# Context combinations on VectorE, and a new order of the work on all engines, in a Fourier-attention and expert kernel

## The edit

The contexts of batches 1 to 3 are combined on VectorE and no longer on GpSimd. The scaling of the biases at frequency zero (`dc_biases`) goes from VectorE to ScalarE, and `correlate` waits for it. The second chunk of x's third spectrum is put between the first pair's head sums. `correlations(1)` stands directly behind `head_sums(3)`, both ahead of `output_spectrum(0)`. `turn_tokens(3)` and `logits(3)` stand ahead of the first experts, and `router(1)`, `ranks(1)`, `slots(1)` follow earlier. The lists of VectorE and ScalarE are reordered with it. The core of the diff:

```diff
 # GpSimd
             weights_low(0)
-            context(pool, 1)
-            context(pool, 2)
             weights_low(1)
-            context(pool, 3)
...
             convolve(0)
+            add_bias(3)
+            convolve(1)
             correlate(3)
-            convolve(1)
-            add_bias(3)
 # ScalarE
+            def dc_biases():
+
+                act.wait_ge(s["small_in"], 16)
+                act.mul(dc[:, :, :, :].rearrange("p k c r -> p (k c r)"), dc_raw, float(L)).then_inc(s["dc_ok"], 1)
...
             normalise_x(0)
+            dc_biases()
...
-            x_spectrum(2)
+            act.copy(eb_sb[:, :], eb_raw).then_inc(s["ebhi_ok"], 1)
+            exponentials(0)
             k_out(2)
             picks()
-            exponentials(0)
...
+            exponentials(1)
             y_out(0)
-            exponentials(1)
             y_out(1)
+            weights_out(1)
             tokens_out(0)
...
+            tokens_out(3)
+            log_root(3, "var2_ok", "ln2_ok", "rs2_ok")
             blocks_norm(0, 0)
 # VectorE
-            dc_biases()
             x_combinations(0)
+            context(dve, 1)
             x_statistics(1)
             x_roots(1)
+            c_low(1)
             x_combinations(1)
-            c_low(1)
+            correlate(0)
+            context(dve, 2)
             x_statistics(2)
             x_roots(2)
-            correlate(0)
+            context(dve, 3)
+            correlate(1)
+            c_low(2)
             x_combinations(2)
+            c_low(3)
             x_statistics(3)
             x_roots(3)
-            correlate(1)
-            c_low(2)
-            x_combinations(3)
-            c_low(3)
...
+            x_combinations(3)
+            split_biases()
             rank(0)
             weight_combinations(0)
             correlate(2)
             weights_low(0)
             convolve(0)
-            split_biases()
+            convolve(1)
             correlate(3)
-            convolve(1)
             correlation_spectra(1)
             rank(1)
+            weight_combinations(1)
             residual(0)
-            weight_combinations(1)
+            weights_low(1)
+            convolve(2)
+            residual(1)
             token_variances(0)
-            residual(1)
-            weights_low(1)
+            token_variances(1)
             token_roots(0)
-            token_variances(1)
             token_roots(1)
-            convolve(2)
+            convolve(3)
             router(0)
-            convolve(3)
             slots(0)
...
+            token_roots(3)
+            router(1)
             blocks_final(0, 0)
-            token_roots(3)
-            blocks_final(0, 1)
-            router(1)
-            blocks_final(0, 2)
             slots(1)
             probabilities(1)
+            blocks_final(0, 1)
+            blocks_final(0, 2)
 # TensorE
-            x_spectrum(2)
+            x_spectrum(2, (0,))
             router_means()
             head_sums(0)
+            x_spectrum(2, (1,))
             head_sums(1)
             correlations(0)
             k_spectrum(2)
+            q_spectrum(2)
             turn_weights(0)
-            q_spectrum(2)
...
+            head_sums(3)
+            correlations(1)
             output_spectrum(0)
-            head_sums(3)
             back_to_time(0)
-            correlations(1)
+            turn_weights(1)
             output_spectrum(1)
+            weight_spectrum(1)
             turn_tokens(0)
-            turn_weights(1)
+            spread_weights(2)
             back_to_time(1)
-            weight_spectrum(1)
             logits(0)
-            spread_weights(2)
             turn_tokens(1)
+            output_spectrum(2)
             logits(1)
+            spread_weights(3)
+            back_to_time(2)
             ranks(0)
-            spread_weights(3)
-            output_spectrum(2)
-            back_to_time(2)
             output_spectrum(3)
             turn_tokens(2)
             back_to_time(3)
             logits(2)
+            turn_tokens(3)
+            logits(3)
             first = experts_of_blocks(0)
             turn_blocks(0, 0)
             turn_blocks(0, 1)
             experts(0, 0, first)
-            turn_tokens(3)
+            ranks(1)
             turn_blocks(0, 2)
             experts(0, 1, first)
-            logits(3)
```

More of the change, by code:

```diff
@@ L521, in _ @@
             k_out(0)
+            x_spectrum(0)
             log_root(1, "var_ok", "ln_ok", "rs_ok")
-            x_spectrum(0)
             normalise_x(1)
             c_spectrum(1)
+            x_spectrum(1)
+            k_out(1)
             log_root(2, "var_ok", "ln_ok", "rs_ok")
             normalise_x(2)
[L528 to L531, removed]
             c_spectrum(2)
@@ L534, in _ @@
             c_spectrum(3)
+            x_spectrum(2)
+            log_root(3, "var_ok", "ln_ok", "rs_ok")
+            normalise_x(3)
             gate()
             output_bias()
-            x_spectrum(2)
+            act.copy(eb_sb[:, :], eb_raw).then_inc(s["ebhi_ok"], 1)
+            exponentials(0)
             k_out(2)
             picks()
-            exponentials(0)
-            act.copy(eb_sb[:, :], eb_raw).then_inc(s["ebhi_ok"], 1)
             tables_out()
@@ L548, in _ @@
             v_out(3)
+            exponentials(1)
             y_out(0)
-            exponentials(1)
             y_out(1)
+            weights_out(1)
             tokens_out(0)
             log_root(0, "var2_ok", "ln2_ok", "rs2_ok")
-            weights_out(1)
             tokens_out(1)
             log_root(1, "var2_ok", "ln2_ok", "rs2_ok")
+            y_out(2)
             router(0)
-            y_out(2)
+            y_out(3)
+            tokens_out(2)
             log_root(2, "var2_ok", "ln2_ok", "rs2_ok")
-            tokens_out(2)
-            y_out(3)
+            tokens_out(3)
+            log_root(3, "var2_ok", "ln2_ok", "rs2_ok")
             blocks_norm(0, 0)
             blocks_norm(0, 1)
+            blocks_out(0, 0)
             blocks_norm(0, 2)
-            blocks_out(0, 0)
-            log_root(3, "var2_ok", "ln2_ok", "rs2_ok")
-            tokens_out(3)
             blocks_out(0, 1)
+            router(1)
             blocks_norm(0, 3)
             blocks_out(0, 2)
-            router(1)
             for k in range(3, PAIRS):
@@ L639, in correlate @@
             def correlate(b):
+                dve.wait_ge(s["dc_ok"], 1)
                 wait(dve, "prod_ok", b - 1)
@@ L714, in split_biases @@
                 dve.scalar_tensor_tensor(eb_sb[:, :], f32(eb_sb[:, :]), parts[:, 0:1], eb_lo, ALU.mult, ALU.add).then_inc(s["eb_ok"], 1)
[L716 to L720, removed]
             def router_weights():
@@ L885, in _ @@
             token_variances(2)
+            token_roots(2)
             residual(3)
-            token_roots(2)
             token_variances(3)
+            token_roots(3)
+            router(1)
             blocks_final(0, 0)
-            token_roots(3)
-            blocks_final(0, 1)
-            router(1)
-            blocks_final(0, 2)
             slots(1)
             probabilities(1)
+            blocks_final(0, 1)
+            blocks_final(0, 2)
             for k in range(3, PAIRS):
@@ L929, in project, with x_spectrum @@
                 mm.then_inc(s[done], 1)
-            def x_spectrum(b):
+            def x_spectrum(b, chunks=range(C)):
                 wait(pe, "xc_ok", b)
-                for c in range(C):
+                for c in chunks:
                     wait(pe, "xf_ok", b - 1, c + 1)
@@ L1168, in _ @@
             experts(0, 0, first)
-            turn_tokens(3)
+            ranks(1)
             turn_blocks(0, 2)
             experts(0, 1, first)
-            logits(3)
             turn_blocks(0, 3)
             experts(0, 2, first)
-            ranks(1)
             for k in range(3, PAIRS):
```

## The program it belongs to

```python
# attention, queries = layernorm(x), keys = values = ctx
q, k, v = queries @ Wq.T + bq, keys @ Wk.T + bk, values @ Wv.T + bv      # 16 heads of 16
corr = irfft(rfft(q) * conj(rfft(k)), n=L, axis=1).mean(axis=-1)         # per head
weights, delays = top_k(corr, 6)
w = softmax(weights)
out = sum_over_delays(w * v_shifted_by_delay) @ Wo.T + bo
x = x + tanh(g_xattn) * out
# experts
n = layernorm(x)
probs = softmax(n @ router_w.T + router_b)
y = (n @ expert_w[argmax(probs)].T + expert_b[argmax(probs)]) * max(probs)
x = x + tanh(g_ffn) * y
```

## Baseline

| what | before |
|---|---|
| median of 3 runs | 233.43 us (233.27 to 236.66) |
| the profiled execution's own time | 233.97 us |
| its span | 232.1 us |
| PE busy | 182.0 us (78%) |
| DVE busy | 121.2 us (52%) |
| ACT busy | 71.7 us (31%) |
| POOL busy | 89.8 us (39%) |

### Profiler output for the unedited kernel

How to read it: one execution, slowest core, us unless ns; L and a number is a source line. 1 busy time by engine, 2 the same in 40 slices (tenths; PEclk the granted TensorE clock), 3 DMA queues, 4 the chain that set the end, 5 groups by cost and what they waited for, 6 DMA issues and landing times. The chain is left out here.

```text
span 232.1 us, 2691 instructions
## 1 busy us (share of the span) xinstructions
PE 182.0 (78%) x876; PEld 142.7 (61%) x876; DVE 121.2 (52%) x331; ACT 71.7 (31%) x157; POOL 89.8 (39%) x89
## 2 busy tenths in 40 slices
PE   8964997979949999999399669973679980189950
PEld 8934774869236667884287648863569960078840
DVE  2599689892156299003767769826025930004330
ACT  2350507377051422310221102041553610466200
POOL 0279254164300735600000113670033177777772
PEclk9997999999799999999978556998589997559996
DMA  6998930006999000000000000126501023962321
GB/s 224 358 310 269 329 165 0 0 0 166 181 137 208 0 3 0 0 0 3 1 0 0 0 0 0 66 99 205 163 30 63 0 102 106 319 231 90 113 107 52
DMA packets 23309, 23.80 MB, mean 103 GB/s; under 512 B 5088, under 2 KB 20960, under 8 KB 23040
## 3 DMA queue, kind: packets, MB, share of 16 engines
q1 hardware_dynamic: 21088, 17.57, 27.9%
q0 software_dynamic: 2208, 6.07, 7.2%
HBM read 13.57 MB, written 10.06 MB: 102 GB/s over the span
## 5 line engine op out<-in xcount | busy, mean ns | idle before, releaser
L1108 PE MATMUL bank<-ew_raw,m 128*128 x120 | 33.2, 408 | 0.0
L1089 PE MATMUL bank<-small,x_f 128*128 128x128 f32 x60 | 11.2, 315 | 19.7 <-ACT x_f L503 14.7
L1108 PEld LDWEIGHTS bank<-ew_raw,m 128*128 128x128 f32 x120 | 22.6, 208 | 2.6
L337 POOL TENSOR_TENSOR vprod<-cc 128x512 f32<-128x512 f32 x4 | 6.5, 1615 | 45.3 <-DVE cc L637 45.3
L363 POOL DMA_INDIRECT out_dram<-early x15 | 14.4, 961 | 21.4 <-DVE early L835 17.5
L1089 PEld LDWEIGHTS bank<-small,x_f 128*128 128x128 f32 x60 | 8.0, 161 | 22.3 <-issue 21.1
L350 POOL DMA_INDIRECT sorted_x<-x_rows,index x16 | 15.5, 971 | 14.8 <-issue 10.7
L835 DVE SCALAR_TENSOR_TENSOR v_sb<-bank,v_sb 128x256 f32<-128x256 f32 x15 | 6.6, 480 | 26.7 <-PE bank L1108 26.6
L327 POOL TENSOR_TENSOR prod<-m 128x512 f32<-128x512 f32 x4 | 5.5, 1374 | 30.8 <-DVE m L637 30.8
L1029 PE MATMUL bank<-w_raw,vprod 128*128 128x256 f32 x64 | 17.3, 432 | 0.0
L1039 PE MATMUL bank<-ctx_sb,inv 128*128 128x256 f32 x64 | 15.5, 398 | 1.4 <-ACT ctx_sb L465 1.4
(11 more groups left out here) (168 smaller groups left out, 386.4 us busy)
## 6 DMA issues: line engine op xcount, KB each, us to landing
sorted_x<-zero SPq DMA_DIRECT2D x4, 960.0 KB, 11.6
ctx_sb<-ctx_dram SPq DMA_DIRECT2D x4, 512.0 KB, 6.3
x_rows<-x_dram SPq DMA_DIRECT2D x4, 512.0 KB, 8.5
ew_raw<-ew_dram SPq DMA_DIRECT2D x1, 2048.0 KB, 9.0
early<-sorted_x SPq DMA_DIRECT2D x3, 520.0 KB, 4.7
v_sb<-sorted_x SPq DMA_DIRECT2D x3, 520.0 KB, 5.6
inv<-inv_table_dram SPq DMA_DIRECT2D x1, 1024.0 KB, 9.1
w_raw<-wqk_dram SPq DMA_DIRECT2D x1, 512.0 KB, 7.3
```

Of the source, the lines that this page charges most:

```text
L1089: mm = nc.tensor.transpose(block_ps[:, (n % 2 * C + c) * P:(n % 2 * C + c + 1) * P], normed[:, k % SLOTS, (n % 2 * C + c) * P:(n % 2 * C + ...
L1108: mm = matmul(ps, halves[k % SLOTS][:, (n % 2 * C + c) * P:(n % 2 * C + c + 1) * P], w, start=False, stop=(c == C - 1))
```

## Forecast, written ahead of the run

No single engine but the long chain through TensorE, VectorE and GpSimd was taken to bound the kernel; start 4, middle 2 and tail 8 sum to 14 us, 233.4 to about 219.5 us, range 212 to 229.

## Measured

Faster: a run takes 5.3% less time than it did.

The changed kernel takes 221.86 us (median of 4 runs, 221.59 to 222.57), where the kernel before took 233.86 us beside it: a ratio of 0.947, 95% interval 0.939 to 0.955. That is 12.0 us less, against 14 forecast.

What follows compares the result with a forecast made beforehand.

Steps and rivals of the forecast that it cites:

- the last part of the change: Tail: with batch 3's router and slots ahead, the second scatter starts 8 us sooner, at about 177; most comes through.
- The start: First x combination: contexts on VectorE and dc off it nearly end TensorE's 4.49 us wait; counted as 4 us.
- the middle: Later pair's correlation behind its head sums: about 4 us sooner, TensorE stalls some 2 us for GpSimd's product; 2 us gained.
- The strongest way to the other side: VectorE's 6.6 us more delays batches 2 and 3, plus stall and late logits; tail's 8 us eaten, near 234 us.

## Review

### Why the prediction was right, and where it was not

The forecast was 219.5 us, in a range of 212 to 229; the kernel took 221.9, 12.0 us less than before.

**The main cause is the last part of the change: the transposes, logits and router of batch 3 ahead of the first experts.** Put back alone in the changed kernel, it cost 7.7 us (229.58 against 221.87 us); put alone into the kernel before, it gained 7.9 us (228.12 against 236.06). In the traces GpSimd's last output block moved by 8.1 and by 6.4 us with it. All the other parts together, without this one, brought 6.5 us (229.58 against 236.06), and 4.0 at the last output block. The changed kernel was timed on another chip than the runs it is compared with here, but for the one on the bias split, so these sizes are good to about 2 us. The forecast said 8 us for this part, by the mechanism that the traces show: batch 3's logits no longer stand behind the first experts on TensorE, so the second scatter of sorted tokens waits only for the first four blocks' outputs (idle 0.30 us ahead of it, where it was 6.47), and GpSimd, which goes almost without a gap from there to the end, ends the kernel sooner by about as much. The scatters' starts came 29.9 us apart instead of 38.4.

The size of the 8 us had some luck in it. The forecast put the end of the first four outputs at about 177 us, but in the trace of the kernel before it lies at 178.3, the 6.47 us of idle time ahead of 184.80; the wait alone was worth 6.2 us. The other 2.4 us of the 8.5 it had no term for: with batch 3's work done before the first experts and no longer between them, the outputs of these experts came sooner behind the first scatter. With this part put back they came late again, the first of them 24.7 us behind the scatter and not 22.9.

**The start was mis-sized, and its wait misread.** The forecast gave 4 us to the contexts on VectorE and the dc scaling off it, from TensorE's wait of 4.49 us for the first x combination. With the contexts alone back on GpSimd the kernel took 229.0 us, 7.1 more. But that wait stayed away in that run too: TensorE began the first x spectrum at 15.8 us, as in the changed kernel. Before, a VectorE instruction of 12 elements for the dc biases took 1.30 us ahead of that combination, while GpSimd worked on a context; without it VectorE's combination ran at 0.42 us an instruction and GpSimd's stretched to 3.06. That the dc scaling made this difference is read from the traces; it was not put back alone. What the contexts on GpSimd cost is found later, in six VectorE instructions for batch 1: 6.33 us instead of 1.37. The dc scaling and the new orders, without the contexts on VectorE, brought 5.8 us at the first correlation product (35.0 to 29.2 us), and the contexts 3.6 more. At the first scatter nothing was left of the 5.8 without the contexts (148.8 us, 146.4 before), so the 4.5 us gained there in the changed kernel hang on them.

**The step that failed is the middle: "I count 2 us" for the correlation directly behind its head sums.** It costs 4.2 us: with head sums and correlation put back among the output spectrum and the inverse transform of batch 0 the kernel took 217.65 us. The forecast saw a stall of some 2 us for GpSimd's product and set it against a correlation 4 us sooner. The stall was 2.48 us, and behind it TensorE ran at a granted clock of 0.56, so the correlation took 6.27 us instead of 3.62. Those 2.48 us, a second wait of 0.59 and the 2.65 us of the slow clock together are 5.7 us of TensorE. The maxima came 2.0 us sooner than in the run with the old place, of which 1.5 were there already at the first pair's maxima, and what hangs on TensorE's later work, the spread weights, 3.4 us later.

**A loss that the forecast did not see at all:** the split of the expert biases was put ahead of the first pair's maxima. Put back alone, the kernel took 217.45 us, 4.4 less. It held the maxima back by 5.4 us, most of the 6.9 us by which the 9.4 us gained at the first correlation product shrank to 2.5 at the first maxima.

So the sum was near for a mixed reason: 8.5 us between the scatters, where 8 were forecast and 6.2 of them by the wait that was named, and 4.5 at the first scatter where 6 were forecast, made of larger gains and two losses of over 4 us each. The effects of single parts, taken against the changed kernel, need not add up: two of about 7 us gained and two of about 4 us lost make 6.2 us, and the whole change 12.0. What the remaining new orders bring was not measured by itself, and whether the two losses could both be had back in one kernel was not tried.

The strongest way to the other side, VectorE too full for the contexts of batches 2 and 3, did not come about. VectorE was busy 120.5 us, 121.2 before. With the three contexts alone back on GpSimd it was busy 119.1 us, so 6.6 us of contexts made it busy only 1.4 us longer: the rest it got back from instructions that no longer shared their time with GpSimd's.

### What to carry to other kernels

- Ask of a late stage what its last release waits for in each engine's order. Here a small piece (transposes, logits, router of one batch) behind large ones held back a chain of 34 transfers that runs almost without a gap to the end.
- When a piece is moved up to where its input isn't ready, count three things: the stall, the slower clock behind it, and the work that had filled the place. A sooner result is worth less than a full TensorE if the same engine must do what follows.
- Housekeeping on VectorE goes where nothing waits behind it, and not beside large GpSimd instructions; there its duration is theirs.

### What the runs showed of the hardware

An instruction of VectorE on 4 elements a partition took 1.26 us beside GpSimd's context instructions and 0.16 without them, and a tensor_scalar over 256 elements took 2.33 us beside GpSimd's bias addition and 0.35 without it. It goes either way: in one run VectorE kept its 0.42 us and GpSimd's instruction took 3.06 us instead of 1.27. The Trainium skill, "SBUF — State Buffer", section "SBUF: two separate sides", says that the two engines share a pair of ports as an exclusive lock, which whoever starts first holds for the whole instruction; on VectorE's side it counts for instructions with two inputs in SBUF or in a mode that uses both pairs of ports. The trace agrees: the 1.26 us began 0.02 us behind a GpSimd instruction of 1.27 us and ended with it, and where GpSimd took 3.06 us, VectorE had begun 0.04 us before it.

Behind a wait of TensorE of 2.48 us and one of 0.59, with 16 matmuls of 8 columns between them, the granted clock was 0.56, and eight matmuls of 512 columns took 6.27 us; without the waits it was 1.00, and they took 3.62.

Behind one another, GpSimd's row transfers started 1.26 us apart, 0.96 us each and 0.30 between them, whether they scattered sorted tokens or finished blocks.
